# Graph attention scores: three bf16 rounds, or two float32r rounds with the queries split on GpSimd

## What was changed

Keys are kept as one float32r array whose 32 rows of a head hold a high part and the remainder. ScalarE rounds the projection (`key_high`), VectorE subtracts that in the lower rows (`pack_keys`), and the middle and low passes are gone. Queries are copied from PSUM to `q_raw` in fp32 by ScalarE; GpSimd makes the two parts of the next chunk into one half of a double buffer at steps 34 to 40 of each chunk. The first chunk's parts are made by ScalarE and VectorE from PSUM, and GpSimd adds them up into `q_raw` for the norms. The scores take two rounds of four matmuls. The squares now read fp32, and four of the ten edge slots of the tail lie in `q_raw`.

```diff
-        kq = sb("kq", [P, 10 * N], BF16)
+        kq = sb("kq", [P, 2 * N + 8 * CH], F32R)
+        q_raw = sb("q_raw", [P, 2, N], F32)
...
+        k_pack = kq[:, 0:2 * N].rearrange("p (g n) -> p g n", g=2)
+        q_parts = kq[:, 2 * N:2 * N + 8 * CH].rearrange("p (u g i n) -> p u g i n", u=2, g=2, i=2)
...
+        HIGH_STEPS, LOW_STEPS, FIRST_STEPS = (34, 38), (36, 40), (10, 14)
... GpSimd
-            def query_low(j, g):
-                at = slice(j * CH, j * CH + CH)
-                pool.wait_ge(q_mid_made, 2 * j + g + 1)
-                nc.gpsimd.tensor_tensor(q_pack[:, g, 2, at], rest_q[:, g, :], q_pack[:, g, 1, at], ALU.subtract)\
+            def query_high(cc, g):
+                at = slice(cc % NC * CH, cc % NC * CH + CH)
+                pool.wait_ge(q_copied, 2 * min(cc, NC - 1) - 1 + g if cc < NC else 2 * NC - 2)
+                if cc >= 2:
+                    pool.wait_ge(scored, 2 * NT * (cc - 1))
+                    pool.wait_ge(first_copied, 2)
+                nc.gpsimd.tensor_copy(q_parts[:, cc % 2, g, 0, :], q_raw[:, g, at]).then_inc(q_hi_made, 1)
+
+            def query_low(cc, g):
+                at = slice(cc % NC * CH, cc % NC * CH + CH)
+                pool.wait_ge(q_hi_made, 2 * cc + g + 1)
+                nc.gpsimd.tensor_tensor(q_parts[:, cc % 2, g, 1, :], q_raw[:, g, at],
+                                        q_parts[:, cc % 2, g, 0, :].bitcast(F32), ALU.subtract)\
                     .then_inc(q_lo_made[g], 1)
...
-                hi = q_pack[:, i, 0, at] if i < 2 else k_pack[:, i - 2, 0, at]
+                hi = q_raw[:, i, at] if i < 2 else k_pack[:, i - 2, at].bitcast(F32)
...
-                if w + 1 < NC and o == 5:
-                    pool.wait_ge(k_lo_made, 2 * (w + 1) + 2)
                 post_mask(k)
...
+                if k in FIRST_STEPS:
+                    first_query(FIRST_STEPS.index(k))
+                if k + 2 * NT < TLS and k % (2 * NT) in HIGH_STEPS:
+                    query_high(k // (2 * NT) + 1, HIGH_STEPS.index(k % (2 * NT)))
+                if k + 2 * NT < TLS and k % (2 * NT) in LOW_STEPS:
+                    query_low(k // (2 * NT) + 1, LOW_STEPS.index(k % (2 * NT)))
... ScalarE, in the steps of the first chunk
-                if w + 1 < NC and o == 5:
-                    key_middle(w + 1)
                 if w + 1 < NC and o == 6:
-                    query_high(w + 1)
+                    query_copy(w + 1)
...
-                if w + 1 < NC and o == 7:
-                    query_middle(w + 1)
... VectorE
+            def first_query_low(g):
+                dve.wait_ge(q_hi_made, g + 1)
+                nc.vector.tensor_tensor(q_parts[:, 0, g, 1, :], ps[:, Q_BANKS[g], :],
+                                        q_parts[:, 0, g, 0, :].bitcast(F32), ALU.subtract).then_inc(q_lo_made[g], 1)
...
                     if o == 3:
-                        key_rests(w + 1)
-                    if o == 5:
-                        for g in range(2):
-                            key_low(w + 1, g)
-                        query_rests(w + 1)
+                        pack_keys(w + 1)
... TensorE
-                if not shifted and t == 0:
-                    pe.wait_ge(q_lo_made[g], c + 1)
+                if t == 0:
+                    pe.wait_ge(q_lo_made[g], k // (2 * NT) + 1)
...
-                for i in range(3):
+                for i in range(2):
                     for hh in range(HG):
-                        last = nc.tensor.matmul(ps[:, bank(k, hh), :], k_pack[rows(hh), g, i % 2, keys],
-                                                q_pack[rows(hh), g, i, queries],
-                                                start=i == 0 and not shifted, stop=i == 2)
+                        last = nc.tensor.matmul(ps[:, bank(k, hh), :], k_pack[rows(hh), g, keys],
+                                                q_parts[rows(hh), c % 2, g, i, :],
+                                                start=i == 0 and not shifted, stop=i == 1)
```

More of the change, by code:

```diff
@@ L6 @@
 F32 = mybir.dt.float32
+F32R = mybir.dt.float32r
 BF16 = mybir.dt.bfloat16
@@ L72, in gnn_kernel @@
         acc_sb = sb("acc_sb", [P, 2, CH], F32)
-        tail_words = sb("tail_words", [P, 2816], F32)
+        tail_words = sb("tail_words", [P, 2256], F32)
         q_shift = sb("q_shift", [P, 2, N], BF16)
@@ L87, in gnn_kernel, with edges @@
         ps = ctx.enter_context(nc.psum_tensor("ps", [P, 8, CH], F32))
-        k_pack = kq[:, 0:4 * N].rearrange("p (g i n) -> p g i n", g=2, i=2)
-        q_pack = kq[:, 4 * N:10 * N].rearrange("p (g i n) -> p g i n", g=2, i=3)
-        edges = kq[:, :].bitcast(FP8).rearrange("p (s t q) -> p s t q", s=10, t=NT // 2)
+        k_pack = kq[:, 0:2 * N].rearrange("p (g n) -> p g n", g=2)
+        q_parts = kq[:, 2 * N:2 * N + 8 * CH].rearrange("p (u g i n) -> p u g i n", u=2, g=2, i=2)
+        edges_kq = kq[:, :].bitcast(FP8).rearrange("p (s t q) -> p s t q", s=6, t=NT // 2)
+        edges_raw = q_raw[:, :, :].rearrange("p g n -> p (g n)").bitcast(FP8)\
+            .rearrange("p (s t q) -> p s t q", s=4, t=NT // 2)
+        def edges(i):
+            s = i % ERING
+            return edges_kq[:, s, :, :] if s < 6 else edges_raw[:, s - 6, :, :]
         bank16 = [ps[:, b, :].bitcast(BF16) for b in range(8)]
@@ L122, in gnn_kernel @@
         bounds = q_words[0:1, 0:P]
-        rest_q = acc_sb
-        rest_k = tb(2 * CH).rearrange("p (g n) -> p g n", g=2)
-        k_hi = tb(CH).bitcast(BF16).rearrange("p (g n) -> p g n", g=2)
+        k_hi = tb(2 * CH).rearrange("p (g n) -> p g n", g=2)
         wq_sb = tb(2 * P).rearrange("p (g n) -> p g n", g=2)
@@ L146, in gnn_kernel @@
         k_hi_made, q_hi_made = sem("k_hi_made"), sem("q_hi_made")
-        k_rest_made, q_rest_made = sem("k_rest_made"), sem("q_rest_made")
-        k_mid_made, q_mid_made = sem("k_mid_made"), sem("q_mid_made")
+        q_copied, first_copied = sem("q_copied"), sem("first_copied")
         k_lo_made, q_lo_made = sem("k_lo_made"), [sem("q_lo_made0"), sem("q_lo_made1")]
@@ L293, in load_edges @@
             j, half = i // 2, i % 2
-            sp.dma_start(edges[:, i % ERING, :, :], m_dram[j, :, half * HALF:(half + 1) * HALF, :])\
+            sp.dma_start(edges(i), m_dram[j, :, half * HALF:(half + 1) * HALF, :])\
                 .then_inc(edges_in[i % ERING], 16)
@@ L821, in sums @@
                     last = nc.tensor.matmul(ps[:, BANK_A[j % 2], :], h_parts[:, t, :],
-                                            edges[:, i % ERING, t % HALF, :], start=t == 0, stop=t == NT - 1)
+                                            edges(i)[:, t % HALF, :], start=t == 0, stop=t == NT - 1)
                 if end == HALF:
@@ L835, in last_sums @@
                     last = nc.tensor.matmul(ps[:, sum_bank(j, u), at], h_parts[:, t, :],
-                                            edges[:, i % ERING, t % HALF, at], start=t == 0, stop=t == NT - 1)
+                                            edges(i)[:, t % HALF, at], start=t == 0, stop=t == NT - 1)
                 if end == NT:
@@ L909, in gnn_kernel @@
         gm_s = gm_part(N)
-        gm_q = gm_part(6 * P // 2).bitcast(BF16).rearrange("p (g i q) -> p g i q", g=2, i=3)
+        gm_q = q_parts[:, 0, :, :, 0:P]
         gm_c = gm_part(2 * H).rearrange("p (a h) -> p a h", h=H)
@@ L951, in maximum_vector @@
                 nc.vector.tensor_scalar(gm_mask, gm_adj, 0.0, -BIG, ALU.is_equal, ALU.mult)
-                nc.vector.tensor_copy(gm_q, q_pack[:, :, :, ds(T * P, P)]).then_inc(gm_converted, 1)
-                dve.wait_ge(gm_converted, T + 1)
+                nc.vector.tensor_copy(gm_q[:, :, 0, :], q_raw[:, :, ds(T * P, P)]).then_inc(gm_converted, 1)
+                dve.wait_ge(gm_converted, 2 * T + 1)
                 settle(dve)
+                nc.vector.tensor_tensor(gm_q[:, :, 1, :], q_raw[:, :, ds(T * P, P)], gm_q[:, :, 0, :].bitcast(F32),
+                                        ALU.subtract).then_inc(gm_converted, 1)
                 for h in range(H):
@@ L977, in maximum_tensor @@
             with pe.Fori(0, NT) as T:
-                pe.wait_ge(gm_converted, T + 1)
+                pe.wait_ge(gm_converted, 2 * T + 2)
                 settle(pe)
@@ L984, in maximum_tensor @@
                     for kb in range(NC):
-                        for i in range(3):
+                        for i in range(2):
                             last = nc.tensor.matmul(ps[:, kb, :], gm_q[row, g, i, :],
-                                                    k_pack[row, g, i % 2, kb * CH:(kb + 1) * CH],
-                                                    start=i == 0, stop=i == 2)
+                                                    k_pack[row, g, kb * CH:(kb + 1) * CH],
+                                                    start=i == 0, stop=i == 1)
                     last.then_inc(gm_scored, 1)
@@ L1149, in root, with first_query @@
                         .then_inc(offset_made, 1)
-            def query_low(j, g):
```

(76 more changed lines are left out.)

## What the kernel has to compute

```python
qkv = (layer_norm(x, g1, be1) @ w_qkv).reshape(n, 3, 8, 16)
q, k, v = qkv[:, 0], qkv[:, 1], qkv[:, 2]
scores = jnp.einsum('nhd,mhd->hnm', q, k) * SCALE
attn = softmax(jnp.where(adj != 0, scores, -inf))       # 8 x 4096 x 4096
out = jnp.einsum('hnm,mhd->nhd', attn, v).reshape(n, 128)
x = x + out @ w_proj + b_proj
x = x + gelu(layer_norm(x, g2, be2) @ w1 + b1) @ w2 + b2
...                                                      # second layer, on the same adj
```

## Baseline

| | us |
|---|---|
| median of 3 runs | 1210.74 |
| the profiled execution, its own time | 1212.64 |
| its span in the trace | 1210.8 |
| TensorE matmul busy | 1136.3 (94%) |
| VectorE busy | 1094.9 (90%) |
| ScalarE busy | 1054.4 (87%) |
| GpSimd busy | 926.9 (77%) |

### Its profile

The page is one execution under the profiler, slowest core; times in us unless marked ns, Lnnn a source line. Parts: engine busy times, 40 slices in busy tenths (PEclk is TensorE's granted clock), DMA queues, the critical chain, the costliest instruction groups (busy, mean ns, idle before and its releaser), DMA issues.

```text
span 1210.8 us, 31138 instructions
## 1 busy us (share of the span) xinstructions
PE 1136.3 (94%) x11554; PEld 317.8 (26%) x11554; DVE 1094.9 (90%) x1580; ACT 1054.4 (87%) x1210; POOL 926.9 (77%) x993
## 2 busy tenths in 40 slices
PE   5888899999999999999999999999999999899896
PEld 2222221111211112111211111121121112477554
DVE  6888989999999999999999999999999999675576
ACT  4999999999999999999999999999999999333200
POOL 5677668999999999999998878888888887453111
PEclk8999999999999999999999999999999999899898
DMA  5131123433333333333333333333333332536251
GB/s 158 54 105 53 50 83 111 121 90 88 106 89 89 88 106 89 89 88 106 89 89 88 106 89 89 89 106 90 88 89 106 89 89 70 145 111 272 76 169 38
DMA packets 45599, 119.21 MB, mean 98 GB/s; under 512 B 8609, under 2 KB 22754, under 8 KB 35202
## 3 DMA queue, kind: packets, MB, share of 16 engines
q1 hardware_dynamic: 32130, 98.39, 25.6%
q0 software_dynamic: 9216, 16.78, 7.4%
q10 hardware_dynamic: 4096, 1.97, 0.6%
HBM read 93.92 MB, written 23.20 MB: 97 GB/s over the span
## 4 chain that ended last, share of the span: by engine, by line
ACT 66%; PE 17%; issue 10%; DVE 6%; POOL 1%; DVEq 0%; DMA 0%; POOLq 0%; ACTq 0%
ACT probs L1310 37%; ACT probs L1304 26%; PE ps L821 4%; DVE probs L1429 3%; PE ps L1622 3%; PE ps L764 2%; PE ps L755 2%; PE ps L1539 1%; DVE acc_sb L1439 1%; PE ps L1534 1%; PE ps L872 1%; PE ps L772 1%; PE ps L835 1%; PE ps L728 1%; PE ps L1647 1%
## 5 line engine op out<-in xcount | busy, mean ns | idle before, releaser
L1429 DVE SCALAR_TENSOR_TENSOR probs<-m,ps 128x512 f32<-128x512 bf16 (+1 forms) x1024 | 924.0, 951 | 33.2 <-PE ps L1622 15.4
L1310 ACT ACTIVATE probs<-probs 128x1536 f32<-128x1536 f32 x512 | 839.0, 1639 | 0.9
L1198 POOL TENSOR_TENSOR probs<-probs,m 128x512 f32<-128x512 f32 x512 | 596.6, 1166 | 143.6 <-ACT probs L1304 93.9
L1647 PE MATMUL ps<-probs,v_sb 128*17 128x512 f32 x4096 | 537.0, 597 | 0.0
L1622 PE MATMUL ps<-kq 32*128 32x512 bf16 x6144 | 425.0, 379 | 44.0 <-DVE probs L1429 19.6
L1304 ACT ACTIVATE probs<-ps 128x512 f32<-128x512 f32 x512 | 382.0, 746 | 8.0 <-PE ps L1622 6.9
L1622 PEld LDWEIGHTS ps<-kq 32*128 32x128 bf16 x6144 | 116.1, 92 | 554.7 <-ACT probs L1304 423.1
L1185 POOL TENSOR_SCALAR m<-adj_in 128x512 bf16<-128x512 int32 x256 | 157.2, 614 | 0.0
L1647 PEld LDWEIGHTS ps<-probs,v_sb 128*17 128x17 f32 x4096 | 73.8, 95 | 196.4 <-issue 183.7
L408 POOL TENSOR_TENSOR v_sb<-v_sb,cols 128x4 f32<-128x4 f32 (+1 forms) x9 | 8.7, 969 | 66.1 <-DVE v_sb L682 66.1
L821 PE MATMUL ps<-kq,probs 128*128 128x512 fp8e4 x224 | 52.2, 393 | 0.0
(11 more groups left out here) (147 smaller groups left out, 536.7 us busy)
## 6 DMA issues: line engine op xcount, KB each, us to landing
adj_in<-in_adj_t SPq DMA_DIRECT2D x64, 1024.0 KB, 5.5
mask_t<-m POOLq DMA_DIRECT2D x64, 256.0 KB, 5.8
kq<-mask_t SPq DMA_DIRECT2D x16, 1024.0 KB, 10.7
attn_t<-acc_sb SPq DMA_DIRECT2D x16, 256.0 KB, 6.4
q_shift<-in_x SPq DMA_DIRECT2D x8, 256.0 KB, 6.1
adj_in<-attn_t SPq DMA_DIRECT2D x16, 128.0 KB
adj_in<-inverse_t SPq DMA_DIRECT2D x8, 256.0 KB
adj_in<-in_x SPq DMA_DIRECT2D x8, 256.0 KB
```

The source lines that it names most:

```text
L1198: nc.gpsimd.tensor_tensor(pr, pr, m01[:, (k // 2) % MRING, :], ALU.mult).then_inc(postmasked, 1)
L1310: nc.scalar.activation(pr, pr, ACT.Exp, scale=UNIT).then_inc(exped, 1)
L1429: nc.vector.scalar_tensor_tensor(out=pr, in0=m.to_broadcast([P, n, CH]), scalar=1.0, in1=ps[:, b:b + n, :], op0=ALU.subtract, op1=ALU.add)\
L1647: last = nc.tensor.matmul(ps[RT * hh:RT * hh + VW, 6 + g, :], v_sb[:, t, h * VW:(h + 1) * VW], probs[:, k % SLOTS, hh // 2, (hh % 2) * CH: ...
```

## Forecast, written ahead of the run

ScalarE was taken to set the pace, with the gain in the first chunk: 1210.7 us minus 13 (copies) minus 2.5 (start) plus 1 (GpSimd) gives about 1196 us, between 1184 and 1206 us.

## Timing with the edit

New time over old: 0.9896, so faster.

The kernel after takes 1198.41 us (median of 4 runs, 1198.01 to 1202.10) beside 1210.80 us of the kernel before on the same chip (1210.43 to 1212.31). The ratio is 0.9896, with a 95% interval of 0.9884 to 0.9909: 12.4 us faster. The profiled execution of after took 1202.1 us, with a span of 1200.3 us; the other three were at most 1198.41, so its trace is about 3.7 us longer than a typical run. The profiled execution of before was 1.9 us above its median; the two traces differ by 10.5 us.

A forecast was written before the change was run, and what follows sets the result against it.

The forecast's parts named there:

- The main mechanism: First query chunk: ScalarE, busy 59.17 of 60 us, sets the pace, so dropping its middle copies must bring the gain.
- The first chunk: Dropping 28 ScalarE middle copies for chunks 1 to 7 frees about 15 us, of which 13 us were counted.
- Scores that "bring nothing": Seven later chunks: ScalarE busy 99.77 of 100 us, so fewer score matmuls bring nothing; TensorE only waits longer.
- VectorE does not take over: First chunk: VectorE loses as many passes, 0.75 us each, so it should not become the engine setting the pace.
- The start: Second score step: it waited 3.34 us for GpSimd's query part; VectorE makes it from PSUM, about 2.5 us less.
- GpSimd nearly full: Each chunk: four added query operations, 4.7 us, on GpSimd busy 95.6%; four steps of lead absorb delay; 1 us added.
- The way to slower: Scores: two float32r rounds might cost about 1.05 us, a step 2.0 us, ending near 1270 us; chance of slower 0.13.

## Review

### Why the prediction was right, and where its terms were off

**The main cause.** ScalarE sets the pace of the first query chunk, and the change takes 28 copies of 128x512 off it. With the copies put back alone into the new kernel, the 8 steps that prepare a chunk took 21.99 us instead of 21.00, and the kernel 1205.7 us instead of 1198.4; with the copies alone left out of the old kernel they took 21.27 us instead of 22.31, and the kernel 1204.3 us instead of 1211.4. That is 1.0 of the 1.31 us by which the 8 steps became shorter, and about 7 of the 12.4 us.

**Direction and sum.** The forecast was 1196 us with a range of 1184 to 1206; 1198.41 us was measured. The main mechanism was the one named, but that the sum came out within 2.4 us is in part luck, as its errors partly cancel: the copies gave about 7 us and not 13, the start 0.5 us in the trace and not 2.5, and the shorter scores, put at nothing, some 3 us (an estimate: 0.3 us in each of seven periods and 1.3 us in the later chunks).

**The first chunk, mis-sized.** The prediction counted 15 us of ScalarE time and kept 13. Two of the old copies took 1.04 us from the start of the first to the start of what came next, so 28 took 14.6 us: the size of the work was right. Only 1.0 of 2.08 us in 8 steps reached the end. Most of the rest became waiting: with the copies alone left out of the old kernel, ScalarE's idle time rose from 0.40 to 1.11 us in 8 steps. In the new kernel it is 0.83 us, of which 0.26 us is a wait for the second query projection; there a chain through VectorE's mask, 1.98 us of projections and the next scores is about as long as ScalarE's own work. The six periods together gave 7.85 us, and 10.14 us had been gained when the first chunk ended.

**Scores that "bring nothing": the step that failed.** The prediction held that a full ScalarE leaves nothing for shorter scores in the later chunks, and it gave them no term in the first. But 99.77% is not full: with one bf16 round left out of the old kernel, ScalarE's share from 300 to 400 us rose to 100.00 and a chunk shrank from 119.49 to 119.00 us. The new kernel got 119.36 us, 1.3 us over the seven later chunks, which fits a score block that is only 0.08 us shorter (0.67 instead of 0.75 us). In the first chunk the shorter scores are the likely owner of the remaining 0.3 us in 8 steps: that much stayed away when all of the old preparation but GpSimd's low query passes was put back, with its waits (21.99 us against 22.31), and ScalarE, equally busy, then waited 0.10 us in 8 steps where it had waited 0.40 in the old kernel.

**VectorE does not take over: right.** With 28 idle passes put back on VectorE alone, five of the six periods of 8 steps stayed at 20.97 us and the kernel took 1201.4 us, 3 us more than the new kernel. The other period was 2 us longer: a GpSimd mask product started 0.04 us ahead of an idle pass, the pass took 1.67 us instead of 0.74, TensorE waited 2.20 us for VectorE instead of 1.19, and its granted clock then stood at 0.50 (1.2 GHz) for about 3.4 us.

**The start, mis-sized.** 2.5 us were expected from making the second group's last query part, for which TensorE had waited 3.34 us, without GpSimd. The second score step did start earlier, at 19.41 instead of 20.42 us. But VectorE's statistics for a later chunk stand between the masks of the first two steps, and the third score step started at 22.86 us, no earlier than the 22.77 us before: TensorE had waited 2.30 us for those masks. In both kernels its granted clock fell to 0.50 (1.2 GHz) during such a wait, at about 19.7 us before and 22.7 us after, and rose again between 29.5 and 30 us, so that the four projections ahead of the fifth step took 3.65 us in either, instead of 1.98. At the fifth step 0.5 us was left (its first exponential at 30.49 instead of 30.97 us); in the four kernels that add idle work to the new one that exponential came at 28.69 to 30.03 us, so the profiled execution was one of the slower ones. In it the fp32 projections ahead of the scores ran at half the rate for longer (a pair of instructions took 1.91 us at 13.41 us where a pair took 1.02 us at 13.11 us before, with a granted clock of 1.00 in both); why was not tried.

**GpSimd nearly full: right, and cheaper than counted.** 1 us was put down for the four query operations that GpSimd gets in each chunk. Its share rose from 95.63 to 98.33 between 300 and 400 us while ScalarE's rose as well, from 99.77 to 99.96: GpSimd did not hold up the engine that sets the pace. A query high copy took 0.62 us and a low pass 1.29 us, 3.8 us a chunk instead of the 4.7 us counted.

**The way to slower.** The fear was that two float32r rounds cost about 1.05 us, more than the three bf16 rounds, so that the kernel ends near 1270 us. Two rounds took 0.67 us where two bf16 rounds took 0.54 and three 0.75: dearer, but less than three.

### What to carry to other kernels

Where one engine is nearly full, ask of every operation taken off it what the next chain is at that very place: here half of 14.6 us was lost, most of it to waits for TensorE's projections and scores. An engine that is busy 99.77% of a stretch still waits somewhere, and here a shorter stage ahead of it brought that in. When work is put back as an experiment, put its waits and its operands' memories back too, or it measures a collision of its own.

### What the runs showed of the hardware that was not expected

VectorE passes of bf16 with two SBUF inputs and GpSimd's operations lengthen each other. Four such idle passes in 8 steps, with ScalarE's copies also put back, took 737 to 1644 ns each and the 8 steps 23.24 us (22.83 in the one period in which TensorE's granted clock did not fall); with GpSimd held during two of them, and the other two reading PSUM, all took 740 to 748 ns and the 8 steps 21.99 us. The timeline of the kernel with both loads put back, unheld:

```profile
103.23 4.40 DVE L1429 SCALAR_TENSOR_TENSOR spare_dve<-low_big,cols 128x512 bf16<-128x512 bf16 x4
103.81 1.05 POOL L1213 TENSOR_SCALAR m<-adj_in 128x512 bf16<-128x512 int32 x1
...
105.64 1.45 POOL L1226 TENSOR_TENSOR probs<-probs,m 128x512 f32<-128x512 f32 x1 [0.78 <-ACT probs L1337]
```

Four passes last 4.40 us instead of about 3.0, a mask 1.05 us instead of 0.61 and a mask product 1.45 us instead of 1.17. The two runs differ in the hold and in the source of two passes at once, so the shares of these are not told apart. With the passes alone put back, the one of the two that started second was the longer one: a mask product of 1.72 us just behind a pass, or a pass of 1.67 us 0.04 us behind a product of 1.16 us.

The Trainium skill, page "SBUF — State Buffer", section "SBUF: two separate sides", states that a VectorE operation with two SBUF inputs and a GpSimd operation that reads SBUF exclude each other for the whole instruction. The lengthened rows on both engines agree with that in kind, and so do the 740 to 748 ns of the passes that ran with GpSimd held or from PSUM.
